# One loop for the last edge pass of a recurrent layer and the first stage of a relational layer

## The diff under test

P11 and R11 become one loop over blocks. While block i goes through the relation stage, the cell and the layer norm of block i+1 are done between its groups. R11's pairs of blocks are gone; one block's relation stage runs at a time, with its own banks of PSUM (the four of `D_`), and the cell of both spaces shares three of the other four, the norm the last. Outer products are issued two groups ahead of the picking. The target side's x goes straight into `h[D_]`; its store and the load after the pass are dropped, and so are ACT's copies of the state (line 2070). The second stage P12 is as before.

```diff
--- PE, per block i (more: there is a block i+1)
-            def body(i, par, j, q=q):
-                for u in SPACES:
-                    if u == S_:
-                        head(q, S_, i, par, j, "ld_gs", end_of["P11"][S_])
...
-                    gru(q, u, i, blk(h[u], i))
-                layer_norm(q, space[:1], i)
-            sweep(pe, EB, body)
-            pass_over(pe, "P11")
-            sweep_pairs(pe, lambda blocks: relation_messages(p_["R11"], blocks, 0))
+            def rel_spread(i, g):
+                pe.wait_ge(sig["r_zz"][D_], q.n("r_zz", D_, i, g) + 1 + CREDIT)
...
+                turn((pB, pC)[g % 2][D_], rel_z[g % 2]).then_inc(sig["r_zt"][D_], 1)
+            def rel_products(i, g):
+                pe.wait_ge(sig["r_ztc"][D_], q.n("r_ztc", D_, i, g) + 1 + CREDIT)
+                for half, bank in enumerate((pD, pA)):
+                    pe.wait_ge(sig["r_rgm"][D_], q.n("r_rgm", D_, i, 2 * g + half) - 1 + CREDIT)
...
+            for i in range(EB):
+                more = i + 1 < EB
+                rel_turns(i)
+                rel_spread(i, 0)
+                if q_of(i) > 1:
+                    rel_spread(i, 1)
+                for g in range(Q):
+                    if g < q_of(i):
+                        rel_products(i, g)
+                    if more and g == 0:
+                        last_head(i + 1)
+                        gru_reset(q, S_, i + 1)
+                        last_update(S_, i + 1)
+                    if g + 2 < q_of(i):
+                        rel_spread(i, g + 2)
+                    if more and g == 0:
+                        gru_hidden(q, S_, i + 1)
+                    if more and g == 1:
+                        gru_reset(q, D_, i + 1)
+                        last_update(D_, i + 1)
+                    if more and g == 2:
+                        last_centre(i + 1)
+                        gru_hidden(q, D_, i + 1)
+                    if more and g == 3:
+                        last_variances(i + 1)
+                rel_join(i)
+                if more:
+                    scales(q, last_space, i + 1)
--- ACT
+            for i in range(EB):
+                rel_copies(i)
+                for g in range(min(2, q_of(i))):
+                    rel_spread(i, g)
+                if more:
+                    for u in SPACES:
+                        message_in(q, u, i + 1)
+                    last_gates(S_, i + 1)
+                if q_of(i) > 2:
+                    rel_spread(i, 2)
+                if more:
+                    last_new(S_, i + 1)
+                if q_of(i) > 3:
+                    rel_spread(i, 3)
+                if more:
+                    last_gates(D_, i + 1)
+                    last_moments(i + 1)
+                    last_new(D_, i + 1)
+                    last_root(i + 1)
--- DVE
+            for i in range(EB):
+                rel_outer(i, 0)
+                if i:
+                    rel_scan(i - 1)
+                if q_of(i) > 1:
+                    rel_outer(i, 1)
+                for g in range(Q):
+                    if g < q_of(i):
+                        rel_pick(i, g)
+                    if g + 2 < q_of(i):
+                        rel_outer(i, g + 2)
+                    if more and g == 0:
+                        last_gate(S_, i + 1)
+                    if more and g == 1:
+                        last_blend(S_, i + 1)
+                    if more and g == 2:
+                        last_gate(D_, i + 1)
+                if more:
+                    norm_variance(q, norm, i + 1)
+                    last_blend_ab(D_, i + 1)
+                    norm_root(q, norm, i + 1)
+                    norm_refine(q, norm, i + 1)
+                    rel_onehot(i + 1)
+                    norm_apply(q, norm, i + 1, [blk(h[S_], i + 1)])
+                    last_blend_c(D_, i + 1)
+            rel_scan(EB - 1)
--- SP
-            pass_io("P11", x_load=SPACES, x_store=(D_,))
-            sp.dma_start(h[D_][:], x_sp[D_]).then_inc(dma["ld_x"][D_], 16)
+            for i in range(EB):
+                for u in SPACES:
+                    if i:
+                        kind = "ln_c" if u == S_ else "xb"
+                        sp.wait_ge(sig[kind][u], q.n(kind, u, i - 1) + 1 + CREDIT)
...
+                    sp.dma_start(fit(xb[u], i), x_sp[u, :, col(i)]).then_inc(dma["ld_x"][u], 16)
```

More of the change, by code:

```diff
@@ L231, in plan @@
         add_tab(f"T{k}")
-    add("P11", "ld_x xb hn m gin npre" + GRU, s="head" + LN, d="st_x", alternate="ld_gs")
-    for name, more, table in (("R11", "", "T11"), ("P12", "head ld_gs", "T12")):
+    add("P11", "ld_x xb hn m gin npre" + GRU, s="head scan" + LN, alternate="ld_gs")
+    for k in RJ.split():
+        per = {"rd": 2 * Q, "r_zz": Q, "r_zt": Q, "r_ztc": Q, "r_rg": 2 * Q, "r_rgm": 2 * Q}.get(k, 1)
+        out["P11"].use(before, k, D_, per, EB, [per * size // Q for size in SIZES] if per > 1 else None)
+    add_tab("T11")
+    for name, more, table in (("P12", "head ld_gs", "T12"),):
         add(name, s="scan", alternate=more)
@@ L241, in plan @@
     add("P13")
-    out["P13"].use(before, "ld_x", D_, 1, 1)
     alternate_only("P13", "xb of ot oc")
@@ L532, in gnn_kernel @@
         end_of = {"P0": ("scan", "ln"), "P1": ("scan", "l0x"), "P2": ("scan", "g"), "P3": ("g", "g"), "P4": ("scan", "g"),
-                  "P5": ("scan", "hs"), "P11": ("ln", "xb"), "R11": ("scan", None), "P12": ("scan", None)}
+                  "P5": ("scan", "hs"), "P11": ("scan", "xb"), "P12": ("scan", None)}
         end_of.update({k: ("scan", "hs") for k in GRU_PASSES})
@@ L1688, in _, with last_head, last_update @@
-            tables("T11", "R11")
+            def last_head(i):
+                landed_n(pe, "ld_gs", i % 2, q, i, i // 2)
+                bank_read(q, "npre", S_, i)
+                turn(fit(pA[S_], i), G[i % 2][S_], q_of(i)).then_inc(sig["head"][S_], 1)
+            def last_update(u, i):
+                bank_read(q, "z", u, i)
+                mm(fit(both_z, i), wt["hz"], blk(h[u], i), start=True, stop=False)
+                mm(fit(both_z, i), wt["iz"], fit(w[0][u], i), start=False, stop=True).then_inc(sig["gz"][u], 1)
+                if u == D_:
+                    bank_read(q, "npre", D_, i)
+                mm(fit(pA[S_], i), wt["in"], fit(w[0][u], i), start=True, stop=True).then_inc(sig["gin"][u], 1)
@@ new lines, in rel_join @@
+            def rel_join(i):
+                pe.wait_ge(sig["r_rgm"][D_], q.n("r_rgm", D_, i, 2 * q_of(i) - 1) + 1 + CREDIT)
+                mm(fit(pA[D_], i), wt["rel_b0"], fit(rel_hot_t, i), start=True, stop=False)
+                pe.wait_ge(sig["rd"][D_], q.n("rd", D_, i, 2 * q_of(i) - 1) + 1 + CREDIT)
+                for k in range(q_of(i)):
+                    last = mm(pA[D_][:, k * P:k * P + P], rel_sum[:, k * P:k * P + P], mat["ident"],
+                              start=False, stop=(k == q_of(i) - 1))
+                last.then_inc(sig["r_mf"][D_], 1)
@@ L1690, in body @@
+            tables("T11", "P11")
             def body(blocks, q=p_["P12"]):
@@ L2700, in _, with last_gate, last_blend @@
-            sweep(dve, EB, body)
-            pass_over(dve, "P11")
-            stored(dve, "st_x", D_, q.last("st_x", D_) + 1)
-            sweep_pairs(dve, lambda blocks: relation_messages(p_["R11"], blocks))
-            tables("T11", "R11")
+            last_bank = pB[S_], pB[S_]
+            last_inputs = pA[S_], pA[S_]
+            def last_gate(u, i):
+                gate(q, u, i, last_bank)
+                sum_new(q, u, i, last_inputs)
+            def last_blend(u, i):
+                last_blend_ab(u, i)
+                last_blend_c(u, i)
```

153 lines of the change are left out of this document (131 added, 22 removed).

## What the kernel has to compute

```python
# third layer, each of six steps
m = jax.nn.relu(agg)                       # agg: messages summed by target node, plus a bias
r = jax.nn.sigmoid(ir + hr); z = jax.nn.sigmoid(iz + hz)
n = jnp.tanh(inn + r * hn)
h = (1.0 - z) * n + z * h
...
x = x + h                                  # residual
h = jnp.maximum(_layernorm(x, axis=-1), 0.0)
# fourth layer, first of its two stages
hp = jnp.einsum('ni,rqio->nrqo', h, W)     # R=8 relations, Q=4 truth values
msg = jnp.einsum('eq,eqo->eo', tv, hp[src, etypes]) + jnp.einsum('eq,eqo->eo', tv, b[etypes])
x = jnp.tanh(jax.ops.segment_sum(msg, dst, num_segments=N))
```

## Where the time went without the edit

| | |
|---|---|
| time, three runs | 7390.52 us median (7389.99 to 7393.18) |
| the profiled execution | 7414.89 us, of which 7413.1 us are the span of the trace |
| busy: PE, DVE, ACT, POOL | 5529.2, 4496.8, 2478.7, 3539.8 us |
| P11, first `head` to last norm | 4939.1 to 5289.0 us |
| R11, to the last scan | 5289.0 to 5526.0 us |
| tables T11 | 5526.1 to 5540 us |

### One profiled run, no edit

One profiled execution on the slowest core, in us unless ns is written; L12 is line 12 of the kernel. 1 busy time (PEld: TensorE's weight loads), 2 busy tenths in 40 slices (PEclk: granted clock), 3 DMA queues, 4 the chain that ended last, 5 costly groups with the idle time before them and its releaser, 6 DMA issues.

```text
span 7413.1 us, 70951 instructions
## 1 busy us (share of the span) xinstructions
PE 5529.2 (75%) x21045; PEld 2544.4 (34%) x21045; DVE 4496.8 (61%) x6673; ACT 2478.7 (33%) x4074; POOL 3539.8 (48%) x3814
## 2 busy tenths in 40 slices
PE   1896898444568867787878787866766787999998
PEld 0343443222223322323232323233444433444443
DVE  5465333113455678796979697963566545666666
ACT  1564333211123321221212121223321245666665
POOL 3777774567655554554546363636107566500000
PEclk9997888765557877898989898977888888999999
DMA  5001555322346589797969796951100001000000
GB/s 171 11 11 39 194 211 196 95 81 85 97 125 169 145 287 353 246 334 234 335 238 332 237 335 235 333 182 38 35 19 13 20 13 28 24 21 24 21 21 21
DMA packets 572066, 1039.69 MB, mean 140 GB/s; under 512 B 112302, under 2 KB 306499, under 8 KB 570788
## 3 DMA queue, kind: packets, MB, share of 16 engines
q1 hardware_dynamic: 458724, 976.22, 37.9%
q0 software_dynamic: 112960, 58.94, 4.4%
HBM read 828.11 MB, written 222.61 MB: 142 GB/s over the span
## 4 chain that ended last, share of the span: by engine, by line
PE 36%; DVE 22%; issue 16%; POOL 15%; DMA 6%; ACT 5%; SPq 1%; DVEq 0%; POOLq 0%; ACTq 0%
POOL gathered L891 11%; DVE ring L2210 6%; PE ps L1411 5%; PE ps L1043 4%; PE ps L1193 2%; POOL pair_slot L940 2%; PE ps L1194 2%; PE ps L1198 2%; DVE blocks L2210 2%; POOL edge_rows L1025 2%; PE ps L1105 1%; PE ps L1534 1%; DVE scan L2141 1%; PE ps L1166 1%; DMA table<-w 1%
## 5 line engine op out<-in xcount | busy, mean ns | idle before, releaser
L891 POOL DMA_INDIRECT gathered<-table,idx_slot x2156 | 2093.7, 971 | 975.9 <-issue 548.3
L2210 DVE TENSOR_TENSOR ring<-ring,ps 128x1024 f32<-128x1024 f32 (+2 forms) x808 | 838.5, 1077 | 84.6 <-PE ps L1094 60.9
L1043 PE MATMUL ps<-mats,gathered 128*128 128x128 f32 x1029 | 205.3, 339 | 593.4 <-DMA gathered<-table,idx_slot 553.6
L1105 PE MATMUL ps<-ring,mats 128*32 128x512 f32 (+2 forms) x3232 | 522.4, 613 | 149.4 <-DVE ring L2210 102.6
L883 POOL COPY idx_slot<-idx_row 128x16 int32<-128x16 int32 (+2 forms) x154 | 32.6, 212 | 1079.1 <-SPq L596 1042.8
L2277 DVE SCALAR_TENSOR_TENSOR x_block<-ps,bias,blocks 128x512 f32<-128x512 f32 x300 | 224.6, 749 | 369.7 <-PE ps L1198 369.5
L1198 PE MATMUL ps<-ring,wts 128*128 128x512 f32 x600 | 344.5, 658 | 126.7 <-ACT blocks L1782 126.5
L1043 PEld LDWEIGHTS ps<-mats,gathered 128*128 128x128 f32 x1029 | 137.1, 168 | 735.6 <-DMA gathered<-table,idx_slot 587.7
L1411 PE MATMUL ps<-w,en 128*128 128x512 f32 (+2 forms) x896 | 384.1, 590 | 0.0
L1193 PE MATMUL ps<-ring,wts 128*128 128x512 f32 x600 | 332.3, 636 | 39.8 <-ACT ring L1796 31.1
L2493 DVE TENSOR_SCALAR ring<-ps,en2b 128x512 f32<-128x512 f32 (+2 forms) x224 | 153.2, 684 | 312.8 <-PE ps L1411 312.4
(11 more groups left out here) (319 smaller groups left out, 12786.1 us busy)
## 6 DMA issues: line engine op xcount, KB each, us to landing
ring<-net SPq DMA_DIRECT2D x634, 512.0 KB
blocks<-net SPq DMA_DIRECT2D x212, 512.0 KB
net<-ring SPq DMA_DIRECT2D x176, 512.0 KB
en<-net SPq DMA_DIRECT2D x105, 512.0 KB
ring_end<-net SPq DMA_DIRECT2D x105, 512.0 KB
gathered<-table,idx_slot POOLq DMA_INDIRECT x2352
table<-w SPq DMA_DIRECT2D x143, 256.0 KB, 2.8
ring<-net SPq DMA_DIRECT2D x114, 256.0 KB
```

Source lines behind the costliest of these rows:

```text
L891: pool.indirect_dma_start(dests(k), None, rows, bass.IndirectOffsetOnAxis(ap=dst[:, k:k + 1], axis=0)).then_inc(done, 16)
L1043: last = nc.tensor.transpose(dst[:, k * P:k * P + P], src[:, k * P:k * P + P], mat["ident"])
L1105: last = mm(message[t * D:t * D + D, 0:wd(i)], adders[2 * m + c], ring[slot][:, c * wd(i):(c + 1) * wd(i)], start=(m == 0 and c == 0), sto ...
L2210: v.tensor_tensor(pair, pair, state, ALU.mult).then_inc(sig["pr"][S_], 1)
```

## A guess before measuring

No single engine bound P11 and R11; chains and waits made 46.2 us per full block. The sum 10.9 + 22 + 28 + 10 x 36.5 + 31 + 13 = 470 us, against 587.0, took 117 off 7390.5: 7273.5 us, range 7240 to 7330.

## Measured

The kernel now needs 1.7% less time.

| | before | after |
|---|---|---|
| time, four runs each | 7391.85 us median (7389.99 to 7408.7) | 7275.05 us median (7260.88 to 7286.18) |
| after / before | | 0.9828, 95% interval 0.9814 to 0.9842 |
| profiled execution | 7414.89 us | 7265.62 us (span 7263.8) |
| first `head` to tables T11 | 587.0 us | 455.3 us |
| a full block, both stages | 46.2 us | 34.15 us in eight of ten, 39.14 and 38.38 in two |

The first view is the busy times by stretch of the kernel after, as in the earlier trace rows (start:end, length, then PE, PEld, DVE, ACT and POOL, granted clock, DMA share, GB/s): the whole loop, its first two full blocks and two of the eight that follow.

A forecast was written before the change was run, and what follows sets the result against it.

The forecast's parts named there:

- The walk of a block: One full block of the joined loop, followed along three engine queues: 34.5 us with TensorE at its high level throughout.
- I take 2 us in each block: Clock fall after TensorE's 3.2 us stop ahead of the fourth group's turn: 2 us more, 36.5 us per full block.
- The ends: Loop's start and finish: fill 10.9 us, first two iterations 22 and 28, last full block 31, last block 13.
- The sum: First head to tables: 470 us against 587.0, 117 us less, giving 7273.5 us against the median.
- Costed at nothing: Gathers (21.6 us a block), x loads, dropped stores, load and copies, two 1.28 us table loads a block: no time.
- Turns alone let the clock fall: Rival: from block-end join to first products only turns run, so the clock falls; 2.2 us a block, 7298 us; 10%.
- Slower: the clock stays low: Rival: TensorE's path at the low level, 49.5 us a block, 7428 us; slower from 47 us a block; 8%.
- The queues fit better: Rival: TensorE's products come earlier than walked; at 30 us a block the kernel takes 7202 us; 7%.

The follow-up runs named there:

- filled_both: Changed kernel with matmuls that nothing reads in TensorE's 3.08 us stop ahead of group 3's turn and at the block's end; 7246.21 us.
- filled: Changed kernel with three matmuls that nothing reads in TensorE's 3.08 us stop ahead of group 3's turn; 7274.29 us.
- filled_turns: Changed kernel with matmuls that nothing reads in the 3.08 us stop, and unread turns instead of matmuls at the block's end; 7258.77 us.
- serial: Changed kernel with the split undone: a block's relation stage issued whole, then the next block's cell and norm; 7403.2 us.
- serial_filled: Changed kernel with the split among groups undone and TensorE's stops filled with matmuls that nothing reads; 7354.29 us.
- before_filled2: Kernel before the change, with matmuls that nothing reads in P11's 5.56 us stop and at its block's end; 7364.63 us.
- reorder_early: Changed kernel with the next block's steps reordered, block-end stops filled, and group 0's products ahead of group 1's turn; 7225.86 us.
- reorder_filled: Changed kernel with the next block's steps placed elsewhere among the groups, and unread matmuls around the norm's scaling turns; 7217.46 us.

## Review

### Why the prediction was right, and where it was not

**The walk of a block held.** 34.5 us were forecast at the high level, 34.15 measured; the idles of VectorE 1.7, 3.9 and 3.3 against 1.61, 3.75 and 3.13; TensorE's stop 3.2 against 3.08. VectorE's 25.3 us were 24.86. `filled_both` is the walk's case by itself (no fall anywhere): 34.15 in nine of ten.

**The step that failed is the term "I take 2 us in each block" for the clock's fall, 36.5 us per full block.** Eight of ten blocks had no fall at all. The other two had one behind the stop and, besides, began at the low level from a fall at the end of the block before; they cost 4.99 and 4.23 us over 34.15. Ten full blocks took 350.8 us (4991.20 to 5341.96) instead of 365: 14.2 less. I had weighed one stop against two rows of R11, one with a fall, one without; `filled` shows that the fall does not belong to that one stop: with it filled, the clock fell elsewhere, in five blocks.

**The ends held in their sum, part by part less well.** Fill 10.8 us (4927.53 to the end of the first norm at 4938.35) against 10.9; the first two iterations 52.9 (4938.35 to 4991.20) against 50; the last full one 29.1 against 31; the last block 11.8 against 13: 104.6 against 104.9. That the misses of 2.9, 1.9 and 1.2 us cancel is luck.

**The sum.** The loop took 455.3 us where 470 were forecast, 131.7 less than before instead of 117. By the prediction's own reckoning that gives 7390.5 - 131.7 = 7258.8 us, not 7273.5. That the first four runs have their median at 7275.05, within 1.6 us of the forecast, is luck and hides this miss: the nine runs of the two groups of the changed kernel have theirs at 7265.62, and the 46 runs of the kernel before have theirs at 7402.23. The range (7240 to 7330) holds either.

**Costed at nothing, and so found:** POOL's gathers take 21.4 us a block (5107.78 to 5129.2) and then wait for `head` on TensorE, 12.71 us in the profile; of the two table loads of 1.28 us a block the second ends 0.7 us ahead of its need (5130.21 against 5130.91). The first does not, though I had put it so: its activation follows right behind, at 5110.25, 0.75 after the end of the matmul it reads. But the gate behind that waits for TensorE (L1651, 5113.42), so the load costs nothing there. From T11 to the last scan of P12 it is 315.8 us against 314.8.

**The rivals.** *Turns alone let the clock fall* had the place half right. In the long blocks of `filled` the fall does come at the block's end, and costs 3.0 us (37.16 less 34.15) rather than 2.2. But the turns are not the cause: the same turns stand in eight blocks without a fall, and in `filled_turns` more turns take the fall away. The Trainium skill ("TensorE: Matmul & The Clock Gate", Part 4: PE-mode transpose) has it that a transpose does not count as PE activity in the way a matmul does, and that the full clock does not engage for it. `filled_turns`, with 7.4 us of nothing but turns and products of 1.89 us behind them, speaks against that here. *Slower: the clock stays low* is a real mechanism: `serial` shows it, with 46.3 us a block at a clock of 0.78 where the prediction put the turning point at 47, and its time is that of the kernel before. What keeps the changed kernel from it is not shown. It goes with the split, but not through a shorter longest stop: the longest in a late block of `serial` is 2.84 us (5407.39), in the changed kernel 3.08, and `serial` lost its clock in every full block. `serial` has nine stops of 0.56 to 2.84 us in that block, the changed kernel six of 0.96 to 3.08 in a steady one; which of this counts stays open. *The queues fit better* did not happen in this order, as argued, but its 30 us a block and 7202 us are about what another order gives: 30.2 and 7217.

**Where the 12 us a block came from.** One loop with nothing split gained nothing (46.3 against 46.2). The rest, 12.1 us to 34.15, is 7.4 us of overlap and 4.7 of clock by `serial_filled`. The kernel before gives nearly the same split: 23.3 us of `before_filled2` and R11's 18.9 are 42.2 us, near the 41.6 of `serial_filled`. The look-ahead by two groups is not a part of the 7.4, as `serial` has it too; in the split loop its lack costs 2.3 us when the clock is up, and 6.9 with a fall. The prediction's sum had the clock's part in it without naming it, as low-level matmuls in the earlier trace rows.

### What to carry to other kernels

Price a fused loop in two sums: the walk of its queues with every matmul at the high level, and the stops that the walk leaves on TensorE, each with and without a fall behind it; here the clock was 4.7 of the 12.1 us a block between `serial` and the changed loop. To tell overlap from clock, fill the stops with matmuls or turns that nobody reads and look at the block again; when one stop is filled, look for the fall at the next. And compare the stage's own length in the profiles: with equal loops, medians of four runs were 12.6 us apart here.

### What was not expected of the hardware

- The same stop in the same loop let the clock fall in the first two full blocks and never again in the eight that followed, in two profiles alike (39.14 and 38.38; 39.31 and 38.44). `reorder_early` falls in every second block, `reorder_filled` in every third. What decides which block falls was not settled; it is not the length of the stop before it alone.
- Stops of 1.36 and 0.96 us at a block's end were followed by a fall in `filled`, while 3.08 us were not in eight blocks of the changed kernel.
- Added work made a kernel faster four times: 7388.4 and 7364.63 us against some 7400 before, 7354.29 against 7403.2, 7217.46 against 7242.05.
- Behind the start of P12's last scan, in stages that no edit touches, eight of the eleven profiles with one loop are 1565 to 1566 us long, the other three 1562 to 1569; the three with P11 and R11 apart are 1570 to 1575. The clock there differs between before and after in some stretches of 100 us (0.94 against 0.98 and 0.95 against 1.00); why was not tried.
